# Local cross-attention: reciprocals as powers on GpSimd, one more pair summed by transposes, weights and first q tile reordered

### Which function is being tuned?

```
q = split(rmsnorm(x_tokens, gamma_q) @ Wq.T)
kn = rmsnorm(ctx, gamma_kv)
k = split(kn @ Wk.T)
v = split(kn @ Wv.T)
mask = (jnp.abs(ctx_pos - ctx_index_per_token[:, :, None]) <= 1)[:, None]
scores = jnp.einsum('bhqd,bhkd->bhqk', q, k) / math.sqrt(hd)
w = jnp.where(mask, jnp.square(jax.nn.relu(scores)), 0.0)
denom = jnp.maximum(w.sum(-1, keepdims=True), EPS_DEN)
out = jnp.einsum('bhqk,bhkd->bhqd', w / denom, v)
return x_tokens + out @ Wo.T
```

### What was edited?

The reciprocal of the totals moves from VectorE to GpSimd, where it is a power with exponent -1 from a tile of constants. Pair 4 joins those whose three neighbours are summed by transposes. The context comes in one load on ScalarE's queue, so that the key weights are the first load of the other queue; the value weights move ahead of x's first part and the rest of the indices. Of the prologue's matmuls, the first q tile is done before the shifted rows, the second after them and before the first keys; the index is spread in two halves, and some filler matmuls go. The order of the pairs' work on every engine is rewritten to match.

```diff
-    TURNED_THRICE = (LAST - 2, LAST)
+    TURNED_THRICE = (LAST - 3, LAST - 2, LAST)
@@ loads
-            sp.dma_start(gammas_cx_t[:, 1], ctx_t_tiles[:, 1, 0:2 + ROW]).then_inc(in_cx_t[1], 16)
             sp.dma_start(wkv[:, :, 0:D], wkv_t_tiles[:, :, 0:D]).then_inc(in_k, 16)
...
             load_x_t(2)
+            sp.dma_start(wkv[:, :, D:2 * D], wkv_t_tiles[:, :, D:2 * D]).then_inc(in_v, 16)
             load_x(0)
             sp.dma_start(index_all[:, EARLY:T], ...).then_inc(in_index_rest, 16)
-            sp.dma_start(wkv[:, :, D:2 * D], wkv_t_tiles[:, :, D:2 * D]).then_inc(in_v, 16)
@@ vector
-            def invert_total(p):
-                dve.wait_ge(bounded, 2 * p + 2)
-                wait_for(dve, normalised, p)
-                nc.vector.reciprocal(inverse[:], total_b[:]).then_inc(inverted, 1)
...
             multiply_keys(7)
-            invert_total(6)
+            weigh_late(6, 0)
             sum_heads_last(0)
-            weigh_late(6, 0)
+            sum_heads_last(1)
             sum_weights_last(0)
-            sum_heads_last(1)
-            invert_last(0)
+            sum_weights_last(1)
             weigh_late(6, 1)
-            sum_weights_last(1)
             weigh_late(7, 0)
-            invert_last(1)
+            weigh_late(7, 1)
             finish_fifth()
-            weigh_late(7, 1)
@@ gpsimd
+            nc.gpsimd.memset(minus_one[:], -1.0).then_inc(minus_one_ready, 1)
...
+            def invert_total(p):
+                pool.wait_ge(bounded, 2 * p + 2)
+                wait_for(pool, normalised, p)
+                nc.gpsimd.tensor_tensor(inverse[:], total_b[:], minus_one[:], ALU.pow).then_inc(inverted, 1)
+            def invert_last(a):
...
+                nc.gpsimd.tensor_tensor(inverse[:, at], total_b[:, at], minus_one[:, at], ALU.pow).then_inc(late_inverted, 1)
@@ tensor, prologue
-            stay_awake(2)
-            stay_awake(3, HALF)
+            stay_awake(2, HALF)
             pe.wait_ge(in_k, 16)
             pe.wait_ge(cx_g_ready, C)
             project_rows(cx_g, 0, k_table)
-            spread_index()
-            pe.wait_ge(max_ready, 1)
-            stay_awake(2, P)
-            shift_rows(0, k_table, 0)
+            spread_index(1)
...
             project_q_tile(0, 0, ps_qy[:, 0]).then_inc(first_q_ready, 1)
+            shift_rows(0, k_table, 0)
+            project_q_tile(0, 1, second_q).then_inc(q_ready, 1)
@@ tensor, end
             pick_values(7)
+            turn_late(0)
             project_out(5, 7)
-            turn_late(0)
+            pe.wait_ge(late_v_weighed, 2)
+            project_out_late(0)
             turn_late(1)
-            project_out_late(0)
             turn_late(2)
```

More of the change, by code:

```diff
@@ L116, in local_attention @@
         inverse = sb("inverse", [P, 2 * HEADS])
+        minus_one = sb("minus_one", [P, 2 * HEADS])
         weight_n = sb("weight_n", [P, 2, NH])
@@ L151, in local_attention @@
         in_index_part = sem("in_index_part")
-        in_cx_t = [sem(f"in_cx_t_{c}") for c in range(C)]
+        in_cx_t = sem("in_cx_t")
         in_index_first = sem("in_index_first")
@@ L217, in local_attention @@
         bounded = sem("bounded")
+        minus_one_ready = sem("minus_one_ready")
         inverted = sem("inverted")
@@ L361, in _ @@
         def _(act):
-            act.dma_start(gammas_cx_t[:, 0], ctx_t_tiles[:, 0, 0:2 + ROW]).then_inc(in_cx_t[0], 16)
+            act.dma_start(gammas_cx_t[:], ctx_t_tiles[:, :, 0:2 + ROW]).then_inc(in_cx_t, 16)
             act.dma_start(index_part[:], index_cols.rearrange("(a b) c -> a (b c)", a=REACH)).then_inc(in_index_part, 16)
@@ L393, in _ @@
             nc.scalar.activation(ones_root[:], ones[:, 0:1], ACT.Sqrt)
-            for c in range(C):
-                act.wait_ge(in_cx_t[c], 16)
+            act.wait_ge(in_cx_t, 16)
             square_context(cx_t, 0)
@@ L401, in _ @@
                 nc.scalar.activation(wq[:, c], wq[:, c], ACT.Copy, scale=gq[:, c]).then_inc(wq_ready, 1)
+            act.wait_ge(beyond_ready, 1)
+            is_beyond = act.value_load(beyond[0:1, 0:1], min_val=0, max_val=1)
             act.wait_ge(rescale_ready, 1)
             round_rows(0, rescale, k_table, 0)
-            act.wait_ge(index_spread, 1)
+            act.wait_ge(index_spread, 2)
             nc.scalar.activation(second_index, spread[1], ACT.Copy).then_inc(second_index_copied, 1)
-            fill_table(table, 0, k_table, 0, (0, 2))
             act.wait_ge(first_q_ready, 1)
             nc.scalar.activation(q[:, 0, 0], ps_qy[:, 0], ACT.Copy).then_inc(first_q_copied, 1)
-            act.wait_ge(beyond_ready, 1)
-            is_beyond = act.value_load(beyond[0:1, 0:1], min_val=0, max_val=1)
+            fill_table(table, 0, k_table, 0, (0, 2))
+            act.wait_ge(q_ready, 1)
+            nc.scalar.activation(q[:, 0, 1], second_q, ACT.Copy).then_inc(q_copied, 1)
             with act.If(is_beyond > 0):
@@ L471, in weigh_last @@
                 nc.scalar.activation(weight[:, LAST % 2, at], positive[:, at], ACT.Square).then_inc(late_weighed, 1)
-            act.wait_ge(q_ready, 1)
-            nc.scalar.activation(q[:, 0, 1], second_q, ACT.Copy).then_inc(q_copied, 1)
             copy_q(1)
-            squares(0)
             weigh(0)
-            squares(1)
-            copy_q(2)
             round_rows(1, rescale, v_table, 0)
             nc.scalar.activation(scaled_v, centre[1], ACT.Copy, scale=rescale[:]).then_inc(scaled_v_ready, 1)
+            squares(0)
+            copy_q(2)
+            squares(1)
+            fill_table(table, 1, v_table, 0, range(NEIGHBOURS))
             weigh(1)
@@ L484, in _ @@
             squares(2)
-            fill_table(table, 1, v_table, 0, range(NEIGHBOURS))
             weigh(2)
@@ L494, in _ @@
             copy_q(6)
+            squares(7)
             copy_turned(0)
-            squares(7)
             copy_q(7)
-            copy_turned(1)
             weigh(4)
             copy_y(0)
+            copy_turned(1)
+            weigh(5)
+            copy_y(1)
             copy_turned(2)
-            copy_y(1)
-            weigh(5)
             copy_turned(3)
+            weigh(6)
             copy_y(2)
-            weigh(6)
             copy_turned(4)
@@ L556, in _ @@
             nc.vector.memset(shift[:].bitcast(F32), 0.0).then_inc(shift_zero, 1)
-            dve.wait_ge(in_cx_t[0], 16)
+            dve.wait_ge(in_cx_t, 16)
             scale_context(cx_g, cx_t)
@@ L570, in _ @@
             invert_norm(rescale, 0)
+            dve.wait_ge(key_centred, 1)
+            dve.wait_ge(index_spread, 1)
+            nc.vector.tensor_scalar(onehot[:, 0:PAIR], spread[0], key_off_centre[:, 0:1], None,
+                                    ALU.is_equal).then_inc(onehot_ready, 1)
             dve.wait_ge(beyond_ready, 1)
@@ L574, in _ @@
             split_rows(0, rescale, k_table, 0)
[L575 to L578, removed]
             fill_table(table, 0, k_table, 0)
@@ L743, in _ @@
             sum_heads(1)
-            invert_total(0)
             multiply_keys(2)
             sum_heads(2)
-            invert_total(1)
+            weigh_pair(0)
             multiply_keys(3)
-            weigh_pair(0)
-            invert_total(2)
             sum_heads(3)
@@ L753, in _ @@
             multiply_keys(4)
+            sum_heads(4)
             weigh_pair(2)
-            invert_total(3)
-            sum_heads(4)
+            multiply_keys(5)
+            sum_heads(5)
             weigh_pair(3)
-            multiply_keys(5)
-            invert_total(4)
-            sum_heads(5)
+            multiply_keys(6)
             weigh_pair(4)
-            multiply_keys(6)
-            invert_total(5)
             sum_heads(6)
@@ L809, in _ @@
             nc.gpsimd.tensor_scalar(key_off_centre[:], key[:], -(HALF - 1) / 2, 1.0, ALU.add, ALU.mult).then_inc(key_centred, 1)
+            nc.gpsimd.memset(minus_one[:], -1.0).then_inc(minus_one_ready, 1)
+            pool.wait_ge(minus_one_ready, 1)
             pool.wait_ge(key_centred, 1)
@@ L821, in spot_keys @@
                                         ALU.is_equal).then_inc(onehot_rest_ready, 1)
+            def invert_total(p):
[3 more added lines that the diff above has]
+            def invert_last(a):
+                pool.wait_ge(late_bounded, a + 1)
+                pool.wait_ge(normalised, LAST)
+                at = slice(a * HEADS, (a + 1) * HEADS)
+                nc.gpsimd.tensor_tensor(inverse[:, at], total_b[:, at], minus_one[:, at], ALU.pow).then_inc(late_inverted, 1)
             def normalise(p):
@@ L905, in sum_third_late @@
                 nc.gpsimd.tensor_tensor(w[:, a, 0], w[:, a, 0], w[:, a, 2], ALU.add).then_inc(late_summed, 1)
-            add_eps(0)
             sum_weights(0)
-            bound_total(0)
-            pool.wait_ge(in_index_rest, 16)
-            spot_keys(EARLY, MIDDLE)
             pool.wait_ge(v_table["rounded"], 1)
@@ L914, in _ @@
```

(85 more changed lines are left out.)

### What did one profiled run look like?

How to read it: one execution, slowest core, us unless ns; L and a number is a source line. 1 busy time by engine, 2 the same in 40 slices (tenths; PEclk the granted TensorE clock), 3 DMA queues, 4 the chain that set the end, 5 groups by cost and what they waited for, 6 DMA issues and landing times.

```text
span 61.0 us, 1029 instructions
## 1 busy us (share of the span) xinstructions
PE 55.4 (91%) x287; PEld 44.6 (73%) x287; DVE 48.9 (80%) x57; ACT 30.7 (50%) x90; POOL 42.2 (69%) x83
## 2 busy tenths in 40 slices
PE   3999999899599999999999999899897999999920
PEld 2755777768288987868988878597785986889800
DVE  3253444999969998999999999999999999882530
ACT  0945643036982999859846561563037056055000
POOL 4700053600599799699998999999998489999000
PEclk9999999999999999999999999999999999999998
DMA  0499799999999820000000000004001304005962
GB/s 0 80 314 296 221 263 321 296 367 391 369 347 355 294 103 11 0 0 0 0 0 0 5 0 11 0 0 172 0 0 41 131 0 172 0 32 195 320 233 86
DMA packets 7254, 8.27 MB, mean 136 GB/s; under 512 B 704, under 2 KB 6096, under 8 KB 7248
## 3 DMA queue, kind: packets, MB, share of 16 engines
q1 hardware_dynamic: 6784, 7.90, 39.7%
q10 hardware_dynamic: 464, 0.31, 1.6%
HBM read 6.11 MB, written 2.10 MB: 135 GB/s over the span
## 4 chain that ended last, share of the span: by engine, by line
PE 32%; issue 21%; DVE 18%; DMA 17%; SPq 8%; DVEq 1%
DMA wkv<-wkv_t 17%; PE ps_qy L1074 6%; DVE prod L652 6%; PE ps_qy L1021 6%; DVE score L668 5%; DVE wv L711 5%; PE ps_k L1074 4%; PE ps_k L999 3%; PE ps_t L1057 3%; SPq L303 3%; PE ps_v L999 3%; PE ps_v L1057 2%; PE ps_t L972 2%; DVE inverse L698 2%; PE ps_v L1074 2%
## 5 line engine op out<-in xcount | busy, mean ns | idle before, releaser
L1021 PE MATMUL ps_qy<-wq,xt 128*128 128x256 f32 x60 | 14.5, 383 | 0.4 <-ACT q L474 0.2
L1021 PEld LDWEIGHTS ps_qy<-wq,xt 128*128 128x128 f32 x60 | 11.1, 189 | 2.6 <-issue 1.2
L652 DVE TENSOR_TENSOR prod<-ps_k,q 128x1536 f32<-128x1536 f32 x7 | 12.2, 1745 | 0.6 <-PE ps_k L999 0.5
L711 DVE TENSOR_TENSOR wv<-ps_v,weight_n 128x1536 f32<-128x1536 f32 (+1 forms) x8 | 12.3, 1537 | 0.2 <-PE ps_v L999 0.2
L668 DVE TENSOR_REDUCE score<-prod 128x96 f32<-128x1536 f32 x7 | 12.0, 1719 | 0.2
L1074 PE MATMUL ps_qy<-wo,o_t 128*128 128x256 f32 x48 | 11.4, 381 | 0.1
L1074 PEld LDWEIGHTS ps_qy<-wo,o_t 128*128 128x128 f32 x48 | 8.9, 190 | 1.4 <-issue 0.4
L999 PE MATMUL ps_k<-table,onehot 128*128 128x512 f32 (+1 forms) x34 | 8.6, 372 | 0.2 <-DVE prod L652 0.2
L999 PE MATMUL ps_v<-table,onehot 128*128 128x512 f32 (+1 forms) x28 | 7.0, 372 | 0.3 <-DVE wv L711 0.3
L430 ACT ACTIVATE wkv<-xs 128x256 f32<-128x256 f32 x16 | 6.6, 413 | 1.1 <-DMA xs<-x 0.7
L999 PEld LDWEIGHTS ps_k<-table,onehot 128*128 128x128 f32 x34 | 5.5, 189 | 1.7 <-issue 0.8
(11 more groups left out here) (89 smaller groups left out, 79.2 us busy)
## 6 DMA issues: line engine op xcount, KB each, us to landing
xs<-x SPq DMA_DIRECT2D x4, 512.0 KB, 9.9
xt<-x_t SPq DMA_DIRECT2D x3, 512.0 KB, 8.4
y<-xs SPq DMA_DIRECT2D x6, 256.0 KB, 2.2
wkv<-wkv_t SPq DMA_DIRECT2D x2, 256.0 KB, 6.7
xt<-x_t SPq DMA_DIRECT2D x2, 256.0 KB, 3.7
index_all<-index_row SPq DMA_DIRECT2D x1, 512.0 KB, 10.0
wq<-wq_t SPq DMA_DIRECT2D x1, 256.0 KB, 3.4
index_all<-index_row SPq DMA_DIRECT2D x1, 256.0 KB, 6.3
```

The source lines that it names most:

```text
L652: nc.vector.tensor_tensor(prod[:].rearrange(by_pair, a=2, j=NEIGHBOURS), ps_k[:].rearrange(by_pair, a=2, j=NEIGHBOURS), q[:, p % Q_HELD].u ...
L711: return nc.vector.tensor_tensor(wv[:, p % 2, at].rearrange("p (n d) -> p n d", d=HD), values_bank(p)[:, at].rearrange("p (n d) -> p n d", ...
L1021: last = nc.tensor.matmul(to, xt[:, c, at + a * P:at + (a + 1) * P], wq[:, c], start=c == 0, stop=c == C - 1)
```

### How long did it take before?

| | |
|---|---|
| time, median of 3 | 62.43 us (62.30 to 62.59) |
| the profiled execution | 62.77 us, span 61.0 us |
| TensorE matmul busy | 55.4 us, 91% of the span |
| VectorE busy | 48.9 us, 80% |
| GpSimd busy | 42.2 us, 69% |
| ScalarE busy | 30.7 us, 50% |
| TensorE's granted clock | 0.995 of full speed |

### Did it help?

Slower: a run takes 73.6% more time than it did.

The changed kernel takes 108.62 us (median of four runs, 107.66 to 109.15) against 62.51 us before (62.30 to 62.73): 1.736 times as long, 95% interval 1.722 to 1.750. The profiled execution took 107.66 us, with a span of 105.9 us for 61.0.

What follows compares the result with a forecast made beforehand. With TensorE and VectorE both nearly full, time could fall only by TensorE's idling: -0.68 (value weights' wait) - 0.7 (reciprocals) + 0.87 (transposes) = -0.5 us, start and GpSimd even; predicted 61.9 us, range 61.2 to 63.2.

Steps and rivals of the forecast that it cites:

- the likeliest case: On GpSimd: nine powers at 0.3 us each, 2.7 us, against 2.56 us of sums taken away, so GpSimd comes out even.
- the bad case: On GpSimd: a power around 1 us, nine adding 9 us against 2.56; about 64 us; slower by over 0.5% had chance 0.27.
- The start I take as even: At the start: key weights about 0.4 us sooner, but first q tile ahead of the shifted rows; no net change.
- the key weights' earlier issue: At the start: the key weights come about 0.4 us sooner.
- the order of the prologue's work: In the start: the first q tile now stands ahead of the shifted rows, set against the sooner key weights; taken as even.
- value weights earlier: On TensorE's path: the value projection's 0.68 us wait for its weights goes, as they are asked for ahead of two loads.
- VectorE without reciprocals: On VectorE: seven reciprocals go, some 1.8 us, worth say 0.7 us of time where TensorE was idle behind VectorE.
- pair 4's extra transposes: On TensorE: pair 4 turned with twelve transposes instead of four, 1.47 for 0.60 us, adding 0.87 us.

### Why was the prediction wrong?

**The main cause is the price of a power on GpSimd.** The prediction said that no row prices it, and then sized it in the likeliest case at 0.3 us, near an ordinary 128x32 operation of 0.25 us. It measured 5.46 us for 128x32 and 2.93 us for 128x16, 44.1 us for the nine of them, of 46.1 us that the kernel lost. Two edits settle it from both sides: with a multiplication in place of each power, same operands and place, the changed kernel took 66.74 us instead of 108.62, 41.9 us less, and the operations' summed durations differ by as much; with the powers alone put into the kernel before, it took 104.67 us (one run) against 62.46.

**The mechanism of the bad case was named, and its size was wrong too.** The prediction's way to the other side was a power of around 1 us, with 64 us as its time: GpSimd fills, and VectorE and TensorE wait for normalised weights. That is what happened (VectorE waited 27.7 us for them), but at over five times the price. Its 64 us did not follow from its own terms either: 9 us added and 2.56 taken away on an engine without slack is 6.4 us more, and as the runs pass GpSimd's work on to the time nearly in full, an estimate from them is about 68 us. The step that failed is putting two sizes, 0.3 and 1 us, on something that no row bounded. The row of an addition did not price another function of the same form: an element more in each partition costs 2.1 ns in additions and 158 ns in the power. The Trainium skill, GPSIMD Engine Reference, section "3.1 Elementwise — side-by-side cycle accounting", puts a two-input addition there at about 2.6 cycles an element at 1.2 GHz, an estimate of 2.2 ns; the trace agrees with 2.1 ns for additions, and the power measures some 75 times that.

**Why all of it showed in the time.** GpSimd was 97% busy in mid-kernel before (9.74 of 10.00 us from 30 to 40 us). An engine that full has no slack to take 44 us into; and each power stands between a pair's totals and its normalised weights, on the way to everything that follows. After, the powers are 42% of the chain that ended last. In exchange VectorE shed seven reciprocals of 0.34 us, and two of 0.24. TensorE's clock, granted at half behind such waits (0.50 from 44 to 48 us), lengthened single stretches (eight matmuls in 3.09 us for 1.9) but adds little that the total shows: the difference of durations on GpSimd, 41.9 us, already covers the difference in time.

**"The start I take as even" failed as well, by more than the range was wide.** With multiplications in place of the powers the first product of keys and q starts at 15.05 us for 9.94, 5.1 us late, which is why 66.74 and not 62 us was left. Two causes, each shown by undoing it:
- The context now comes as one load of 68 KB on ScalarE's queue, with the key weights' 256 KB as the first load of the other queue. It is used at 4.2 us instead of 2.8, and TensorE stands idle for 1.9 us. With the context in two halves again, one ahead of the key weights, the first product came 2.29 us earlier, the last addition too, and the median fell from 66.74 to 64.93 us (four runs, one of them at 61.53). The prediction counted the key weights' earlier issue as 0.4 us won and did not ask what they would overtake. By the Trainium skill (Trainium Kernel Development and Optimization, section "Key Constraints") loads issued from several engines' queues share the same 16 DMA engines and interleave. The trace agrees: the context's packets, on a queue of their own, begin 0.76 us behind the key weights' (2.91 and 2.15 us), where with the halves they begin at 1.74 us.
- Filler matmuls, whose results nobody reads, were taken away. With two more than before at the very start and the group ahead of the key projection back, the first q tile and the shifted rows took 1.13 and 1.07 us instead of 2.08 and 1.84, and the first product came another 3.03 us earlier, at 9.73 us. The prediction weighed the order of the prologue's work and gave the fillers no term. What they change is TensorE's clock: its full level (2.4 GHz) begins at 4.4 us in the trace with them and at 12.1 us without, and matmuls ahead of it run at half pace, as at the lower level of 1.2 GHz. All five traces with the thinned fillers have it between 12.1 and 15.4 us, the kernel before, and with the powers alone, at 5.8 and 5.9. The Trainium skill, TensorE: Matmul & The Clock Gate, Part 1, warns that the trace's clock events have been seen to be unreliable on trn2; here the events and the matmuls' durations agree.

**What the prediction had right.** It expected the rest (value weights earlier, VectorE without reciprocals, pair 4's extra transposes) to be worth about -0.5 us. From the first product to the end of the last addition of x the kernel before takes 58.84 - 9.94 = 48.90 us; the three traces with multiplications (alone, with the context in two halves, and with the fillers too) take 48.19, 48.19 and 48.20. So this part of the change is worth -0.7 us with an inversion as cheap as a multiplication, near the -0.5 us forecast. That is the sum only, and no run tests its terms one by one. One of them did not come true as stated: with the start mended, TensorE still waits 0.47 us for the value weights (0.68 before), and the 48.20 us are the same as in the runs without that wait. With the start mended the last addition ended 0.91 us earlier than before, but the time, with a late last store, was 63.68 us against 62.33. How the change would do with true reciprocals on VectorE in a fitting order was not tried, and with the powers none of the gain is to be had.

### What carries over to other kernels?

An operation with no row in the profile has no price, and a row of the same form with a simpler function does not bound it: here the factor was 22. If it is to go nine times onto an engine that is 97% busy, measure it by itself first, or exchange it for a cheap function of the same form to see what the rest of the change is worth. Before a load is moved to the head of a queue, ask what small load everything else waits for; and matmuls whose results nobody reads can still be what keeps TensorE at pace. When an engine's order of work is put back, the lists of the others must be put back with it: a mix of two orders that each work (62.5 us, and 66.7 with multiplications) took 79.0 us. And a clock that reads 1.00 where the trace has no entry yet says nothing; set the matmuls' durations beside it.

### What did the runs show of the hardware?

- GpSimd's power of two float32 tiles took 2,929 ns at 16 elements of a partition and 5,458 ns at 32 (within 0.2% in two kernels), so 158 ns for each further element on some 400 ns; VectorE's reciprocal of the same 128x32 tile is 340 ns.
- With the context in two halves TensorE was busy without a gap from 3 to 12 us and yet went through its prologue at half pace; the full clock level begins at 12.1 us in that trace. With two more fillers at the start it begins at 4.4 us, and the key projection took 1.06 us for 1.97. The windows read 1.00 throughout, as the trace has no clock entry ahead of the rise.
- A small load waited behind a large one that another queue had issued at the same time: 68 KB took 3.4 us from issue to landing beside the key weights, its two halves 1.9 and 2.1 us where one goes ahead of them, and its packets began later but were no slower (19 ns each in the median). The 8 KB of indices behind the context on its queue took 3.7 instead of 1.8 us.
- In one trace a store of 128 KB took 3.4 us from issue to landing: its last eight packets moved from 60.2 us on, just as a 16 KB load of instructions ended, 0.9 us after all the others (59.3 us). By these times they stood behind that load.
